# Graph layer with residual normalisation: where W2 is staged, and which engine prepares the first four adjacency pairs

### What is the reference?

```python
# x (8192, 128), adj (8192, 8192), W1 (128, 16), W2 (16, 128, 128), b (16, 128), all float32
def gnn(h, adj, W1, W2, b):
    node = h @ W1
    hw = jnp.einsum('nc,kcf->nkf', h, W2)
    x = jnp.einsum('nk,nkf->nf', node, hw)
    x = adj @ x
    x = x + node @ b
    return jax.nn.relu(x)

out = layernorm(x + gnn(x, adj, W1, W2, b), axis=-1)
```

### What does the change do?

W2 is no longer staged in `scaled` (the tiles that ScalarE's scaling writes) but in blocks 11 to 14 of `acc_sb`, the partial sums' buffer. The first two of its four requests are issued by ScalarE's queue, the other two by SyncE's. ScalarE's first scalings no longer wait for W2's low parts; the drains of the blocks that hold W2 do. VectorE makes the high and the low parts of pairs 0 to 3 before its first scaled adds, in order; ScalarE's high parts and VectorE's low parts in the common loop begin at pair 4.

```diff
+AHEAD = 4
@@
-        w2_sb = scaled[:].rearrange("p s k f -> p (s k) f")
+        w2_home = NB - 1 - K * F // ROWS
+        w2_sb = acc_sb[:, w2_home:NB - 1].rearrange("p n (k f) -> p (n k) f", f=F)
@@
+        def wait_hi(engine, x):
+
+            if x < AHEAD:
+                engine.wait_ge(hi_ahead, x + 1)
+            else:
+                engine.wait_ge(hi_done, x - AHEAD + 1)
@@ SyncE
-            for q in range(4):
+            for q in range(2, 4):
                 sp.dma_start(w2_sb[:, KB * q:KB * (q + 1)],
                              W2[:, 512 * q:512 * (q + 1)].rearrange("c (k f) -> c k f", f=F)).then_inc(w2_in[q], 16)
@@ ScalarE, scale_bank
-                if q == 0:
-                    if tile < 2:
-
-                        act.wait_ge(w2_lo_done, 4)
-                    else:
-
-                        act.wait_ge(folded, 2 * (tile - 1))
+                if q == 0 and tile >= 2:
+
+                    act.wait_ge(folded, 2 * (tile - 1))
@@ ScalarE, at its start
+            for q in range(2):
+                act.dma_start(w2_sb[:, KB * q:KB * (q + 1)],
+                              W2[:, 512 * q:512 * (q + 1)].rearrange("c (k f) -> c k f", f=F)).then_inc(w2_in[q], 16)
             for t in range(HT):
                 hi_of_x(t)
@@ ScalarE, loop
-                if 0 <= x < PAIRS:
+                if AHEAD <= x < PAIRS:
                     hi_part(x)
@@ VectorE, lo_part (and TensorE, pair, the same way)
-                dve.wait_ge(hi_done, x + 1)
+                wait_hi(dve, x)
@@ VectorE
+            def hi_part(x):
+
+                i = x // 2
+                dve.wait_ge(a_in[i], 16)
+                nc.vector.tensor_copy(hi_ring[:, x], a_ring[:, i, 2 * (x % 2):2 * (x % 2) + 2]).then_inc(hi_ahead, 1)
@@ VectorE, drain
                 if c == 0:
+                    if blk >= w2_home:
+
+                        dve.wait_ge(w2_lo_done, 4)
@@ VectorE, before and in the loop
+            for x in range(AHEAD):
+                hi_part(x)
+                lo_part(x)
             for x in range(START + BEHIND, PAIRS + 16):
-                if 0 <= x < PAIRS:
+                if AHEAD <= x < PAIRS:
                     lo_part(x)
```

More of the change, by code:

```diff
@@ L162, in graph_norm_kernel @@
         a_in = [sem(f"a_in{s}") for s in range(AR)]
+        hi_ahead = sem("hi_ahead")
         hi_done = sem("hi_done")
@@ L599, in pair @@
                     pe.wait_ge(drained, u - ACCS + 1)
-                pe.wait_ge(hi_done, x + 1)
+                wait_hi(pe, x)
                 for n in range(2):
```

### What did one profiled run look like?

One profiled execution on the slowest core, in us unless ns is written; L12 is line 12 of the kernel. 1 busy time (PEld: TensorE's weight loads), 2 busy tenths in 40 slices (PEclk: granted clock), 3 DMA queues, 4 the chain that ended last, 5 costly groups with the idle time before them and its releaser, 6 DMA issues.

```text
span 934.8 us, 12924 instructions
## 1 busy us (share of the span) xinstructions
PE 918.0 (98%) x4066; PEld 752.6 (81%) x4066; DVE 835.7 (89%) x1332; ACT 724.9 (78%) x1255; POOL 306.4 (33%) x263
## 2 busy tenths in 40 slices
PE   7899999999999999999999999999999999999996
PEld 5688888888888888888888888888788788788785
DVE  3989999998989898989898989999999999999995
ACT  6978787777778787777777777776877877887883
POOL 4745665554636435346344353221000000000000
PEclk9999999999999999999999999999999999999999
DMA  7267777778787877877777777776999999999990
GB/s 304 69 242 255 260 267 260 251 269 315 279 311 285 302 293 294 302 289 305 287 299 293 298 285 288 299 299 280 417 417 420 412 403 395 411 380 423 401 394 29
DMA packets 46931, 287.12 MB, mean 307 GB/s; under 512 B 5360, under 2 KB 5392, under 8 KB 14096
## 3 DMA queue, kind: packets, MB, share of 16 engines
q1 hardware_dynamic: 44560, 282.11, 78.3%
q10 hardware_dynamic: 2304, 4.20, 1.2%
HBM read 282.09 MB, written 4.19 MB: 306 GB/s over the span
## 4 chain that ended last, share of the span: by engine, by line
PE 97%; DVE 1%; ACT 1%; DMA 1%; issue 0%; SPq 0%; ACTq 0%
PE bank L602 25%; PE bank L604 25%; PE bank L607 25%; PE bank L569 6%; PE bank L570 6%; PE bank L571 6%; PE bank L617 1%; PE bank L545 1%; PE bank L628 1%; DMA scaled<-W 1%; DVE part L439 0%; ACT scaled L332 0%; ACT o_sb L375 0%; SPq L229 0%; DVE lo_ring L420 0%
## 5 line engine op out<-in xcount | busy, mean ns | idle before, releaser
L420 DVE TENSOR_TENSOR lo_ring<-a_ring,hi_ring 128x1024 fp32r<-128x1024 f32 x512 | 619.4, 1239 | 71.6 <-ACT hi_ring L359 68.9
L359 ACT CAST hi_ring<-a_ring 128x1024 fp32r<-128x1024 f32 x512 | 536.0, 1055 | 168.7 <-PE bank L607 155.6
L602 PE MATMUL bank<-hi_ring,mix_lo 128*128 128x512 f32 x1024 | 408.6, 399 | 0.0
L604 PE MATMUL bank<-hi_ring,mix_hi 128*128 128x512 f32 x1024 | 399.3, 390 | 0.0
L607 PE MATMUL bank<-lo_ring,mix_hi 128*128 128x512 f32 x1024 | 315.5, 389 | 0.0
L602 PEld LDWEIGHTS bank<-hi_ring,mix_lo 128*128 128x128 f32 x1024 | 192.6, 188 | 42.7 <-issue 3.4
L604 PEld LDWEIGHTS bank<-hi_ring,mix_hi 128*128 128x128 f32 x1024 | 192.6, 188 | 42.6 <-issue 3.8
L607 PEld LDWEIGHTS bank<-lo_ring,mix_hi 128*128 128x128 f32 x1024 | 192.3, 188 | 41.0
L272 POOL TENSOR_TENSOR scaled<-scaled 128x512 f32<-128x512 f32 x64 | 82.8, 1293 | 319.9 <-DVE lo_ring L420 310.6
L332 ACT ACTIVATE scaled<-bank,node 128x128 f32<-128x128 f32 x512 | 145.4, 367 | 5.0 <-PE bank L571 3.6
L282 POOL TENSOR_TENSOR mix_lo<-mix_raw,mix_hi 128x128 fp32r<-128x128 f32 x64 | 132.4, 2069 | 11.8 <-DVE lo_ring L420 7.6
(11 more groups left out here) (33 smaller groups left out, 239.7 us busy)
## 6 DMA issues: line engine op xcount, KB each, us to landing
a_ring<-adj SPq DMA_DIRECT2D x256, 1024.0 KB, 5.2
xT<-x_cols SPq DMA_DIRECT2D x16, 256.0 KB, 4.9
x_last<-x_cols SPq DMA_DIRECT2D x16, 256.0 KB, 8.1
x_blk<-x_rows SPq DMA_DIRECT2D x16, 256.0 KB, 5.3
out<-o_sb ACTq DMA_DIRECT2D x16, 256.0 KB, 7.4
scaled<-W SPq DMA_DIRECT2D x4, 256.0 KB, 4.3
w_sb<-W SPq DMA_DIRECT2D x1, 8.0 KB, 2.4
w1T_sb<-W1T SPq DMA_DIRECT2D x1, 8.0 KB, 4.7
```

The source lines that it names most:

```text
L359: nc.scalar.copy(hi_ring[:, x % RING], a_ring[:, i % AR, 2 * (x % 2):2 * (x % 2) + 2]).then_inc(hi_done, 1)
L420: nc.vector.tensor_tensor(lo_ring[:, x % RING], a_ring[:, i % AR, 2 * (x % 2):2 * (x % 2) + 2], hi_ring[:, x % RING], ALU.subtract).then_i ...
L602: nc.tensor.matmul(sums, mix_lo[:, slot(t + n)], hi_ring[:, s, n], start=(x == first[u] and n == 0), stop=False)
L604: nc.tensor.matmul(sums, mix_hi[:, slot(t + n)], hi_ring[:, s, n], start=False, stop=False)
```

### How long did it take before?

| what | before |
|---|---|
| time, median of 3 runs | 937.03 us (936.26 to 938.0) |
| the profiled execution: its own time, its span | 936.83 us, 934.8 us |
| TensorE busy (matmuls) | 918.0 us (98%) |
| VectorE busy | 835.7 us (89%) |
| ScalarE busy | 724.9 us (78%) |
| GpSimd busy | 306.4 us (33%) |
| L420, low parts of pairs, VectorE | 512 of 1,239 ns mean |
| L359, high parts of pairs, ScalarE | 512 of 1,055 ns mean |
| L439, scaled adds of 128x128, VectorE | 512 of 342 ns mean |
| HBM traffic | 306 GB/s over the span |

### Faster or slower?

Change in run time: +0.14%.

The changed kernel takes 937.56 us (median of 20 runs, 936.29 to 938.75), the kernel before 936.24 us (median of 20 runs on the same chips, 934.11 to 938.0). The ratio is 1.0014, 95% interval 1.0008 to 1.0020: a small loss, where a gain of 5 us had been forecast. The profiled executions have spans of 934.8 us before and 936.0 us after.

What follows compares the result with a forecast made beforehand. TensorE was taken to bound the kernel from about 50 us on, so only that stage's start counts: 937.0 - 6.4 (pause and clock) - 1.2 (W2) + 2.5 (VectorE's new work) = 931.9, say 932.0 us, range 929.8 to 935.2.

Steps and rivals of the forecast that it cites:

- the W2 part: At the start: two queues and a staging area of its own move this stage 1 to 1.5 us forward; 1.2 us counted.
- what bounds the kernel: From about 50 us on: TensorE, without a pause at full clock, its work unaltered; only that stage's beginning moves.
- the pause near 40 us: Before the steady stage: TensorE stands 2.97 us for tile 7's adds, behind pairs 0 and 1's low parts; it goes.
- The estimate of 6.4 us: Gain before the steady stage: the 2.97 us pause and about 3.4 us of work lost to the lower clock both go.
- I charge 2.5 us: Before tile 0's adds: VectorE's new work ends at 17 to 19 us, adds 1 to 3 us late; TensorE waits.
- The rate of the subtractions: VectorE's new work before tile 0's adds: four low parts take 4.7 us, by the rate of pairs 0 and 1 (2.37 us).
- The first quad: Adjacency data for VectorE's new work: requested at 5.01 us, lands only near 10 us.
- The way to the other side: Late adds hold TensorE 3 us near 18 us, some 7 us at lower clock, second pause: costs 8 to 9, 938 us.

### Why was the prediction wrong?

**The main cause.** Making four pairs on VectorE ahead of its scaled adds holds the adds of the first mix tile back from 16.51 to 22.91 us. TensorE, whose products for the next tile need them, stands 6.42 us, and resumes at the lower clock (granted 0.50 in 20 to 30 us, where the kernel before had 1.00). That gives back all that the change gains: with two pairs ahead instead of four, and nothing else altered, the kernel took 930.91 us against 937.56 (before: 936.39 in the same runs). With the four pairs ahead alone, W2 staged and requested as before, it took 938.9 us; with the W2 part alone (W2 staged in the partial sums' buffer, its requests on two queues, no pair ahead), 934.13 us.

**Right: what bounds the kernel, and the pause near 40 us.** The prediction said that only the start of the steady stage moves, and that the 2.97 us pause for tile 7's adds and the lower clock after it would go. Both went: in 40 to 50 us TensorE is busy 10.00 of 10 us at clock 1.00, where it had 7.03 us at 0.66. From TensorE's first matmul on a pair to the end the profiled kernels took 886.2 us before (48.60 to 934.8) and 885.4 us after (50.56 to 936.0), so it is the start that moves. The estimate of 6.4 us stands: 2.97 us of pause, and about 3.5 us from some 7 us at half the clock. With two pairs ahead, TensorE took 23.3 us (17.41 to 40.70 us) from the product that the new work holds up to its first pair, where the kernel before took 29.4 us (19.16 to 48.60 us) and had still some 1.4 us at the lower clock to come.

**Right in direction, under-sized: the W2 part.** Forecast at 1.2 us, it measured 2.3 us alone (ratio 0.9976, 0.9964 to 0.9987). The first scaling came 1.0 us sooner (8.41 instead of 9.41 us). The rest lies in the first matmuls: they take 0.63 us each, like those elsewhere at clock 0.50, although the granted clock in the rows of that stretch reads 1.00; they become 0.39 to 0.47 us long at about 9.7 us with the W2 part alone and at about 16 us before. Each is one profiled execution, and the switch also moves by itself: 9.7, 9.8, 11.6 and 13.2 us in the four kernels with W2 in its new place, 14.3 and 16.0 us in the two without. So how much of it is due to the change stays open.

**The step that failed: "I charge 2.5 us" for VectorE's new work.** It held that VectorE would end at 17 to 19 us with tile 0's adds 1 to 3 us late. The lengths of the eight operations alone were right: four copies of 0.69 us and four subtractions of about 1.2 us are 7.6 us. They took 11.8 us, and three things were missing.

- The rate of the subtractions was taken from a stretch in which GpSimd stood idle, and nothing was put down for a busy one. Here its folds and its low parts of x run at the same time, and the two engines' operations stretch each other: VectorE's copies took 0.69 to 1.78 us and its subtractions 1.36 to 2.19 us, the first additions of GpSimd's folds 1.56 to 2.27 us instead of 1.28. The engines take turns: from VectorE's first subtraction on, each of its operations is issued while one of GpSimd's runs, and ends 1.08 to 1.09 us (subtractions) or 0.55 to 0.56 us (copies) after that one's end, some 0.14 us less than its length alone. With GpSimd's operations cut to 8 of 128 columns VectorE's eight took 7.6 us under the same DMA load (434 against 429 GB/s in 10 to 13 us), and the kernel 931.58 us. So 4.2 of the 6.4 us by which the adds came late are this contention. In the kernel's common loop GpSimd waits for VectorE's low parts before it folds; ahead of the loop nothing keeps the two apart.
- The first quad landed at 11.1 us rather than near 10, which adds another 1.1 us. The last 1.1 us of the 6.4 are the prediction's own: 10 + 7.6 = 17.6 us against 16.51.
- The price of a pause is not its length. The 2.5 us were to hold both the wait and "perhaps partly" the lower clock; after 6.42 us TensorE ran at the lower clock from 24.17 to 29.86 us, 5.7 us, which is 2.9 us more.

The sum with measured terms: TensorE reaches the place of the pause at 17.75 instead of 19.16 us (-1.4), stands 6.4 us, loses 2.9 us at the lower clock, and saves 3.0 + 3.5 us near 40 us: +1.4 us, where the spans differ by 1.2 us. The way to the other side that the prediction named, late adds near 18 us and then the lower clock, is what came, without the second pause it added. That its time of 938 us is so near is partly luck, since its pause was 3 us and not 6.42; like the measured ratio of 1.0014 it lies within 0.2%, which had a chance of 0.13. Without the contention the charge would have been about right: with GpSimd's operations cut short, VectorE was ready at 17.87 us, TensorE's pause was 1.83 us and the clock stayed up. That this kernel's 931.58 us are so close to the 932.0 forecast is again partly luck, since the W2 part brought more than its 1.2 us, the quad landed sooner, and GpSimd had less to do.

The Trainium skill, page "SBUF — State Buffer", section "Who interferes with whom", states that a VectorE instruction with two inputs in SBUF (the core's on-chip memory, where these tiles lie) contends with a GpSimd instruction that reads SBUF, that copies can contend too when they run in a mode that uses both ports, and that whichever engine issues first then has the shared ports for its whole instruction while the other is blocked. The trace agrees, and shows the blocking for subtractions with two SBUF inputs as well: VectorE's first low part is issued at 11.83 us while a fold runs until 12.94 us, and ends at 14.02 us, 1.1 us after the fold. The page also says that DMA does not contend with compute, which agrees with subtractions of 1.23 to 1.25 us beside transfers at 434 GB/s, in the kernel with GpSimd's operations cut short.

### What carries over to other kernels?

Work moved into an engine's idle time must fit between the moment its data lands and the moment the next engine needs what stands behind it; count from the landing, not from the start of the idle row. Take durations for such work from a stretch in which the same neighbours are active: eight VectorE operations that take 7.6 us when GpSimd's operations are short took 11.8 us beside its full ones. When a move pays at one end and costs at the other, its amount is a setting: here two pairs kept nearly the whole gain (930.91 us) and four lost it (937.56 us).

### What did the runs show that had not been expected?

- The contention falls on both engines and does not shrink with the data: in the kernel with GpSimd's operations cut short, an addition of 128x16 elements took 1.08 us beside a VectorE subtraction (11.27 to 12.35 us) and 0.22 us when VectorE was at its scaled adds, whose main input is in PSUM:

```profile
18.39 1.63 DVE L459 SCALAR_TENSOR_TENSOR part<-bank,node,part 128x128 f32<-128x128 f32 x6
18.62 0.22 POOL L291 TENSOR_TENSOR folded_sum<-scaled 128x16 f32<-128x16 f32 x1 [0.56 <-DVE part L459]
```

- Short pauses of TensorE left its clock alone and longer ones did not: after 0.78, 1.48 and 1.83 us the granted clock stayed at 1.00, after 2.97, 3.03, 6.42 and 6.59 us matmuls ran at the lower level for 5.7 to 6.9 us. What decides between the two was not tested.
- ScalarE's queue took its two W2 requests without delay, but the small W1 load, still on SyncE's queue, landed later: TensorE's first wait ends at 5.21 us instead of 3.71. W2's requests go out on ScalarE's queue from 0.81 us on, W1's on SyncE's at 1.24 us as before. The cost is small but not nothing: W2's first low part is ready at 6.99 us, and the first product follows W1's own matmuls at 7.21 us without a wait (before, it waited for W2 until 7.01 us). With no pair or two pairs ahead the chain of work that ended last begins with the landing of W1 at 4.88 us, so there W1 is the first thing that holds the start; with two pairs it then runs through GpSimd's lengthened folds (1.69 and 1.58 us), so some of the contention is paid there too.
